# A four-stage transformer step: the loop over sequences written out, the last one without its mixer, and the causal attention's preparation split

## The chip, the cores and the metric

One core of one Trainium2 chip runs the whole program. The metric is device time in microseconds (us), from outside one execution; the time before is the median of three executions. Beside it stands one profiled execution, taken by the hardware profiler, with its own outside time and its span from the first to the last instruction. A measurement of this kernel can tell about 0.2% from no change.

## The reference

The input x has B = 4 sequences of T = 1024 tokens with D = 64 features, in float32. Five layers follow one another, four of them added to what was there:

```python
h = token_mixer(x)                                  # A: ((gate * (q k^T)) v) Wo, then a PReLU; no softmax
h = h + relative_attention(layernorm(h))            # B: 4 heads of 16, softmax, relative positions
h = h + causal_block(layernorm(h))                  # C: 4 query heads of 16, 2 key heads, rotary, causal softmax
                                                    # M: 8 SwiGLU experts of 170 hidden units, 2 per token
h = h + cosine_attention(layernorm(h))              # D: 1024 x 1024 cosines, all but the 64 largest of a row
                                                    #    set to 0 ahead of the softmax
h = h + gelu_experts(layernorm(h))                  # E: 8 experts of 256 hidden units, 2 per token
```

In the causal block, with rotary tables cos and sin:

```python
q = q * cos + rotate_half(q) * sin
k = k * cos + rotate_half(k) * sin
scores = q k^T / sqrt(16), minus infinity above the diagonal
att = softmax(scores)
```

The sequences do not depend on one another.

## The kernel before

**Loop and order.** A prologue loads the weights, splits them and runs mixer A of sequence 0. Then `with nc.Fori(0, B) as seq` runs one body four times; a pass works through B, C, M, D and E of sequence `seq`. The next sequence's mixer A is woven into the pass, so that its work stands between that of M, D and E; after the last sequence it works on a copy of the last input and nobody reads its result. The order on each of the five engines (SP for DMA issues, POOL, PE for TensorE, ACT for ScalarE, DVE for VectorE) is written out by hand, in program order, with waits on semaphores in between. At the end of a pass the engines meet, POOL clears the semaphores, they meet again (`nc.all_engine_barrier()`, line 1938), and each engine counts and jumps back (line 840).

**Two-part numbers.** Matrix products take float32 in a faster form that keeps fewer bits. An operand is therefore held as a rounded part (`hi`, written by ACT) and a remainder (`lo`, written by DVE as value minus `hi`, or by POOL for the experts' hidden units), and a product is made with both. For the causal attention and D the parts are stacked in one operand of 128 rows; the step that makes such a stack is here called a split.

**C, the causal attention.** Two query stacks (`c_queries`, heads 0 and 2 with stack 0, heads 1 and 3 with stack 1: `c_queries[hh % 2]`) and two key groups (`c_keys`, heads 0 and 1 with group 0, heads 2 and 3 with group 1: `c_keys[hh // 2]`) are prepared from three projections, k = 1 (the second query stack), k = 0 (the first) and k = 2 (the keys), in this order. Each projection comes from PE twice, as it is and with its halves turned (`project_c(k, x, ...)`, four matmuls each time). DVE multiplies one by `turn_cos` and one by `turn_sin` (lines 1682 and 1684), sums them into `work` (line 1688); ACT rounds `work` into `stack_a`; DVE makes the split (line 1666 for queries, 1671 for the two key groups). A counter `C_rope` counts DVE's steps, and others wait on its value. Meanwhile PE runs `keep_busy(14)` (line 1032), 14 matmuls that nobody reads, and waits for `C_rope` 15, the first key group, before the first scores.

After that come DVE's remainders of the values (line 1542), and then four heads of eight query chunks, 32 rows of steps in all, put in order by `attend_steps`: "S" is a chunk's scores (line 1120, with the mask of line 1123), DVE's row maximum (line 1511) and ACT's exponential (line 1295); "T" is the transposes of a block of probabilities (line 800), rounded by ACT (line 823) and split by DVE (line 829); "AV" is its product with the values (lines 811 and 814). The transposes of four chunks begin when all four have their exponentials, and scores n need the bank that exponential n - 2 has read. In head 0 the first four chunks have no transposes beside them.

**D, the threshold search.** Each of the 1024 rows needs a value above which 64 cosines lie. Rows lie in eight blocks of 128. In each of `COUNTS` = 4 rounds DVE counts the values above the threshold in `BY_VECTOR` = 3 blocks (line 1782), ACT counts in the other five by signs (line 1413); then DVE multiplies two blocks of the next mixer's scores by its gate (`gate_scores`, line 459), and makes the next threshold in small steps (lines 1787 to 1804). Meanwhile PE computes the next mixer's scores and products (`retain_tokens`).

**E, and the end of a pass.** 32 rounds of expert work, with the next mixer's output (`mix_out`, `rectified_low`, `rectified`) among the last ones; then the layer norm of the next sequence's input (`centered`, `squares_of`, a power on POOL, `first_normal` on line 505), then the last sum of `h` (line 1586) and its store.

## Time and profile before

| | |
|---|---|
| median of 3 executions | 2233.47 us |
| lowest, highest | 2231.40, 2236.28 us |
| profiled execution, from outside | 2233.54 us |
| its span | 2231.8 us |
| TensorE's mean granted clock | 0.842 of full speed |
| busy share of the span | PE 76%, DVE 70%, ACT 53%, POOL 22% |

Busy shares are means over stages with different limits; a stage's own chain of waits tells what sets its time. "PEld" is TensorE's loading of weights, which overlaps its matmuls. In the order of time, a line is one instruction or a merged run of equal ones: start, duration, engine, line of the kernel, operation, written tile <- read tiles, shapes, count, and in brackets how long its engine had been idle before it and on what it had waited. "issue" means that nothing the profile shows was waited for. An engine's own control instructions (meetings, branches) carry a q behind its name.

### The profile page before, as it was taken

How to read it: one execution, taken by the hardware profiler on the slowest of the kernel's cores; microseconds unless marked ns; L12 is line 12 of the kernel's file. 1: busy time of each engine (PE TensorE's matmuls, PEld its weight loads, DVE VectorE, ACT ScalarE, POOL GpSimd, SP SyncE). 2: the span in 40 equal slices, each digit the busy share in tenths (PEclk: the TensorE clock that was granted, in tenths of full speed). 3: DMA queues.
4: the chain of work that ended last, by engine and by line, in shares of the span. 5: the costliest groups of instructions: out<-in, count | busy, mean ns of one | idle time of the engine just before them, and what ended most of it. 6: DMA issues, size and time to landing. Idle time of an engine off the chain costs nothing. (4 is left out here: it accounts for less than half of the span.)

```text
span 2231.8 us, 23080 instructions
## 1 busy us (share of the span) xinstructions
PE 1694.1 (76%) x7720; PEld 1216.4 (55%) x7720; DVE 1572.4 (70%) x2600; ACT 1184.3 (53%) x2057; POOL 491.6 (22%) x355
## 2 busy tenths in 40 slices
PE   4589877964859977974777987797386897888468
PEld 2368655623548755651545865564254785666145
DVE  5379675786568867668557967677746896766865
ACT  3147364474726636446463745456563572744646
POOL 5220001510640000421162000060154100033107
PEclk9779888787978979877887988988787897987778
DMA  7330200020041200003014020001103211000300
GB/s 284 96 93 12 85 1 5 19 108 15 6 110 48 78 15 1 5 21 111 10 45 111 12 88 1 5 19 57 66 5 91 66 47 47 1 5 20 113 10 10
DMA packets 35177, 108.49 MB, mean 49 GB/s; under 512 B 9275, under 2 KB 17789, under 8 KB 31566
## 3 DMA queue, kind: packets, MB, share of 16 engines
q1 hardware_dynamic: 33984, 103.79, 15.0%
q10 hardware_dynamic: 1053, 3.01, 0.4%
q8 instruction: 67, 1.10, 0.2%
q14 instruction: 73, 0.59, 0.1%
HBM read 71.73 MB, written 9.31 MB: 36 GB/s over the span
## 5 line engine op out<-in xcount | busy, mean ns | idle before, releaser
L829 DVE TENSOR_TENSOR probsT<-ring,probsT 128x512 fp32r<-128x512 f32 (+3 forms) x512 | 324.4, 638 | 112.8 <-ACT probsT L823 111.7
L823 ACT ACTIVATE probsT<-ring 128x512 fp32r<-128x512 f32 (+3 forms) x512 | 285.6, 558 | 200.9 <-PE ring L800 198.5
L800 PE MATMUL ring<-columns_sb,probs 128*128 128x128 f32 x1856 | 306.4, 286 | 84.5 <-ACT probs L1430 43.3
L937 POOL TENSOR_TENSOR probsT<-probs,probsT 128x512 fp32r<-128x512 f32 x224 | 291.6, 1302 | 194.3 <-ACT probsT L1282 177.6
L800 PEld LDWEIGHTS ring<-columns_sb,probs 128*128 128x128 f32 x1856 | 227.1, 146 | 172.0 <-DVE probsT L829 50.7
L1295 ACT ACTIVATE probs<-scores,nmax 128x1024 f32<-128x1024 f32 (+7 forms) x256 | 236.7, 925 | 74.5 <-DVE nmax L1511 73.4
L1511 DVE TENSOR_REDUCE nmax<-scores 128x1 f32<-128x1024 f32 (+7 forms) x256 | 252.5, 988 | 16.5 <-PE scores L1123 10.0
L501 POOL TENSOR_TENSOR st<-st,exponents 128x8 f32<-128x8 f32 (+1 forms) x25 | 51.2, 2047 | 851.8 <-DVE st L1505 691.9
L811 PE MATMUL context<-probsT,v_pad 128*128 128x512 f32 x448 | 199.9, 446 | 0.0
L1282 ACT ACTIVATE probsT<-probs 128x512 fp32r<-128x512 f32 x224 | 141.5, 632 | 89.2 <-PE context L1162 52.6
L814 PE MATMUL context<-probsT,v_pad 128*128 128x512 f32 x448 | 170.2, 380 | 0.7 <-DVE probsT L829 0.7
L1911 DVE TENSOR_TENSOR probs<-probs,ring 128x512 f32<-128x512 f32 x128 | 86.9, 686 | 85.9 <-PE ring L1151 56.4
L1012 PE MATMUL scores<-rounded,region 128*128 128x512 f32 x320 | 135.0, 422 | 9.3 <-DVE probs L1732 5.6
L1013 PE MATMUL scores<-rounded,region 128*128 128x512 f32 x320 | 131.7, 411 | 0.0
L1032 PE MATMUL ring<-k,posw_hi 128*128 128x512 f32 x352 | 128.0, 523 | 0.0
L1158 PE MATMUL context<-probsT,region 128*128 128x512 f32 x224 | 103.2, 461 | 26.1 <-POOL probsT L937 24.9
L1413 ACT ACTIVATE unread<-probs,cut 128x1024 f16<-128x1024 f32 x80 | 90.8, 1136 | 41.0 <-DVE cut L1804 24.9
L1120 PE MATMUL scores<-q_late,q 128*128 128x512 f32 (+1 forms) x192 | 75.4, 454 | 45.2 <-ACT probs L1295 23.8
L1032 PEld LDWEIGHTS ring<-k,posw_hi 128*128 128x128 f32 x352 | 89.5, 264 | 22.3
L400 PE MATMUL context<-a_retained,f_tok 128*64 128x512 f32 x128 | 69.6, 676 | 41.8 <-DVE a_retained L459 41.8
L1162 PE MATMUL context<-probsT,region 128*128 128x512 f32 x224 | 93.9, 419 | 0.0
L972 POOL MEMSET q_late<- 64x1024 f32 x4 | 3.8, 949 | 387.4 <-PE ring L1079 387.4
(369 smaller groups left out, 3740.1 us busy)
## 6 DMA issues: line engine op xcount, KB each, us to landing
region<-kept_m_hi SPq DMA_DIRECT2D x4, 2304.0 KB, 11.6
a_gate<-in_gateT SPq DMA_DIRECT2D x16, 512.0 KB, 3.4
halves<-in_gateT SPq DMA_DIRECT2D x16, 512.0 KB, 4.4
region<-kept_e_hi SPq DMA_DIRECT2D x4, 2048.0 KB, 9.3
region<-kept_m_lo SPq DMA_DIRECT2D x4, 1536.0 KB, 6.5
q_late<-q SPq DMA_DIRECT2D x16, 256.0 KB, 4.1
region<-kept_e_lo SPq DMA_DIRECT2D x4, 1024.0 KB, 4.7
region<-region SPq DMA_DIRECT2D x12, 256.0 KB, 4.5
```

What stands on the lines that cost most here:

```text
L800: ins = nc.tensor.transpose(R[k % 2][:, chunk(a)], probs[:, x % 2, a, chunk(j)], ident[:])
L811: nc.tensor.matmul(C[x % 2][:, w:HALF], values(x, j), probsT[:, 0, m % SPLIT, w:HALF], start=(x < 2 and j == 0), stop=False, skip_group_ch ...
L814: nc.tensor.matmul(C[x % 2][:, w:HALF], values(x, j), probsT[:, 1, m % SPLIT, w:HALF], start=False, stop=(x >= self.groups - 2 and j == last),
L823: nc.scalar.activation(probsT[:, 0, m % SPLIT, w:HALF], R[k % 2][:, w:HALF], ACT.Copy)\
L829: nc.vector.tensor_tensor(probsT[:, 1, m % SPLIT, w:HALF], R[k % 2][:, w:HALF], f(probsT[:, 0, m % SPLIT, w:HALF]), ALU.subtract).then_inc ...
L937: nc.gpsimd.tensor_tensor(probsT[:, 1, n % SPLIT, :], hidden[:, n % 3, :], f(probsT[:, 0, n % SPLIT, :]), ALU.subtract)\
L1012: mm(bank, hi, x_stack[:, half(j)], start=True, stop=False)
L1013: return mm(bank, lo, x_stack[:, half(j)], start=False, stop=True)
L1032: mm(R[1][:], posw_hi[:, 0, 0:P], k1[:, half(k % 2)], start=True, stop=True)
L1282: return fn(dst, src, ACT.Copy)
L1295: fn(probs[:, g % 2, a, 0:w], att.bank("S", x, 0)[:, 0:w], ACT.Exp, bias=nmax[:, x:x + 1], accum_out=rsum[:, x:x + 1])\
L1511: v.tensor_reduce(nmax[:, n:n + 1], att.bank("S", n, 0)[:, 0:width], X, ALU.max, negate=True)\
```

## The change

1. The loop over sequences is a Python loop, so the program holds its body four times and has no counter and no jump back. `more` is false in the last one.
2. With `more` false, everything of the next mixer is left out: the input's load, its projections on PE and their rounding and splits, the gate loads, the scores, the gating, the products, the mix's way through a DMA, its output, the layer norm behind it, and POOL's last power. DVE then counts four blocks of a search round instead of three, and ACT four instead of five.
3. In the causal attention's preparation the second query stack's two products stay first, but go to tiles of their own (`halves` and the spare third one of `apart_far`). Its sum is made after the row maximum of chunk 1, its rounding stands on ACT behind the exponential of chunk 2, its split on DVE behind the row maximum of chunk 4; the second key group's split stands behind the row maximum of chunk 0. Scores begin at `C_rope` 13, the first key group; head 1 waits for 16.
4. `keep_busy(14)` becomes four times `keep_busy(4)`, each behind one more step of DVE (`C_rope` 9 to 12).

```diff
-BY_VECTOR = 3
+BY_VECTOR = {True: 3, False: 4}
...
-        with nc.Fori(0, B) as seq:
+        for seq in range(B):
+            AD.woven = more = seq < B - 1
+            by_vector_rows = BY_VECTOR[more]
...
-                        pe.wait_ge(sem("C_rope"), 7 + x)
+                        pe.wait_ge(sem("C_rope"), 6 + x)
                         project_c(2, x, [S[x][:, half(j)] for j in range(2)])
...
-                        if n == 2 * NC:
+                        if n == NC:
                             pe.wait_ge(sem("C_rope"), 16)
...
                     pe.wait_ge(sem("padded"), 7)
-                    keep_busy(14)
-                    pe.wait_ge(sem("C_rope"), 15)
+                    for n in range(9, 13):
+                        pe.wait_ge(sem("C_rope"), n)
+                        keep_busy(4)
+                    pe.wait_ge(sem("C_rope"), 13)
                     AC.tensor(pe, scores_c, lambda x, j: v_pad[:, j, x // 2, :])
...
                             if kind == "S":
                                 exponential()
                                 scored.append(x)
+                                if x in with_scores:
+                                    with_scores[x]()
...
-                    for n, k in enumerate((1, 0, 2)):
-                        act.wait_ge(sem("C_rope"), (6, 10, 14)[n])
+                    for n, k in enumerate((0, 2)):
+                        act.wait_ge(sem("C_rope"), (8, 12)[n])
                         copy(stack_a[:, k * T:(k + 1) * T], work[:]).then_inc(sem("C_rounded"), 1)
...
-                    softmax_of(AC, lambda n: (n % NC + 1) * P)
+                    def round_queries_c():
+                        act.wait_ge(sem("C_rope"), 15)
+                        copy(q2_last[:], halves[:]).then_inc(sem("C_rounded"), 1)
+                    softmax_of(AC, lambda n: (n % NC + 1) * P, {3: round_queries_c})
...
-                    order = (1, 0, 2)
-                    for n, k in enumerate(order):
...
+                    turned(0, 1, pair_1)
+                    turned(1, 0, pair)
+                    dve.wait_ge(rope, n_rope[0])
+                    rope_step(v.tensor_tensor(work[:], pair[0], pair[1], ALU.add))
+                    turned(2, 2, pair)
+                    split_queries_c(1, f(stack_a[:, 0:T]), work[:], 0)
+                    dve.wait_ge(rope, n_rope[0])
+                    rope_step(v.tensor_tensor(work[:], pair[0], pair[1], ALU.add))
+                    split_keys_c(0)
                     values_lo("C", 2 * DH, lambda hh: hh // 2)
                     for kind, x, j in AC.steps:
                         if kind == "S":
                             dve.wait_ge(AC.s("scores"), x + 1)
                             row_max(AC, x, (x % NC + 1) * P)
+                            if x == 0:
+                                split_keys_c(1)
+                            elif x == 1:
+                                rope_step(v.tensor_tensor(halves[:], pair_1[0], pair_1[1], ALU.add))
+                            elif x == 4:
+                                split_queries_c(3, f(q2_last[:]), halves[:], 1)
...
-                        for s in range(2 * k, 2 * k + 2):
-                            gate_scores(dve, next_tokens, s)
+                        if more:
+                            for s in range(2 * k, 2 * k + 2):
+                                gate_scores(dve, next_tokens, s)
...
-                    step(v.tensor_scalar(shift, shift, -1.0 / D, None, ALU.mult))
-                    step(centered())
-                    squares_of(xc[:])
-                    power(first_base(), lambda dve: experts_half("E", 1))
-                    step(first_normal())
+                    if more:
+                        step(v.tensor_scalar(shift, shift, -1.0 / D, None, ALU.mult))
+                        step(centered())
+                        squares_of(xc[:])
+                        power(first_base(), lambda dve: experts_half("E", 1))
+                        step(first_normal())
+                    else:
+                        experts_half("E", 1)
                     experts_sum("E").then_inc(sem("result"), 1)
```

`turned` makes the two products of a projection, `split_queries_c` and `split_keys_c` one split each.

## Rows read from the trace of the kernel before

**Rows 1.** The head of the profile's page.

```profile
span 2231.8 us, 23080 instructions
```

**Rows 2.** The order of time where the second sequence begins.

```profile
627.14 0.94 POOL L944 MEMSET ones_stack<- 2x1024 f32 x1 [4.13 <-POOLq L1938]
...
630.65 1.91 PE L1018 MATMUL scores<-columns_sb,sq 128*64 128x128 f32 x8 [7.48 <-issue]
```

**Rows 3.** The order of time where the loop is first entered.

```profile
93.52 0.95 POOL L944 MEMSET ones_stack<- 2x1024 f32 x1 [4.67 <-POOLq L719]
...
93.62 1.88 PE L1018 MATMUL scores<-columns_sb,sq 128*64 128x128 f32 x8 [11.33 <-PEq L719]
```

**Rows 4.** The loop's line: count, shortest/median/longest ns, first and last start.

```profile
L840 PEldq COMPARE_BRANCH  x4: 79/3536/3845, 627.0 to 2230.8; - x4
```

**Rows 5.** A DMA queue in the first and second sequence: packets, MB, share.

```profile
q8 instruction: 15, 0.25, 0.2%
...
q8 instruction: 17, 0.28, 0.2%
```

**Rows 6.** The order of time in the causal attention's preparation, first sequence.

```profile
268.53 0.63 PE L1097 MATMUL scores<-rounded,qk_hi 128*128 128x512 f32 x1
...
268.81 1.23 DVE L1688 TENSOR_TENSOR work<-cosb 128x1024 f32<-128x1024 f32 x1
...
270.14 1.23 DVE L1684 TENSOR_TENSOR cosb<-scores,turn_cos 128x1024 f32<-128x1024 f32 x1
...
272.80 0.39 PE L1097 MATMUL scores<-rounded,qk_hi 128*128 128x512 f32 x1
...
279.90 1.06 ACT L1282 ACTIVATE probsT<-work 128x1024 fp32r<-128x1024 f32 x1 [3.19 <-DVE work L1688]
280.99 2.59 DVE L1671 SCALAR_TENSOR_TENSOR q_late<-probsT,columns_sb,work 64x1024 fp32r<-64x1024 f32 x2 [1.12 <-ACT probsT L1282]
...
282.32 0.47 PE L1120 MATMUL scores<-q_late,q 128*128 128x128 f32 x1 [4.92 <-DVE q_late L1671]
...
283.61 0.89 DVE L1542 TENSOR_TENSOR v_pad<-context,v_pad 128x128 fp32r<-128x128 f32 x4
```

**Rows 7.** The order of time in head 0's rows, first sequence.

```profile
286.10 1.36 DVE L1511 TENSOR_REDUCE nmax<-scores 128x1 f32<-128x384 f32 x2 [1.07 <-PE scores L1123]
...
287.49 0.69 ACT L1295 ACTIVATE probs<-scores,nmax 128x512 f32<-128x512 f32 x1
...
288.32 1.12 PE L800 MATMUL ring<-columns_sb,probs 128*128 128x128 f32 x4
```

**Rows 8.** The order of time in D's scores and search, last sequence.

```profile
2050.14 0.79 PE L1226 MATMUL scores<-q,q_late 128*128 128x512 f32 x1 [0.25 <-DVE q_late L1757]
...
2066.32 1.15 ACT L1413 ACTIVATE unread<-probs,cut 128x1024 f16<-128x1024 f32 x1 [4.03 <-DVE cut L1773]
2066.32 1.28 DVE L1782 TENSOR_SCALAR_CACHE_REDUCE unread<-probs,cut 128x1024 f16<-128x1024 f32 x1
...
2069.93 1.22 DVE L459 TENSOR_TENSOR a_retained<-scores,a_gate 128x1024 f32<-128x1024 f32 x1
...
2072.26 0.16 DVE L1789 TENSOR_SCALAR cut<-cut 128x3 f32<-128x3 f32 x1
...
2077.13 1.22 DVE L459 TENSOR_TENSOR a_retained<-scores,a_gate 128x1024 f32<-128x1024 f32 x1
...
2080.16 0.16 DVE L1789 TENSOR_SCALAR cut<-cut 128x3 f32<-128x3 f32 x1
```

**Rows 9.** The order of time at the end of the last sequence.

```profile
2226.40 0.69 PE L1170 MATMUL scores<-columns_sb,halves 64*128 64x64 f32 x4 [0.79 <-DVE halves L1581]
...
2227.67 0.69 DVE L1586 TENSOR_TENSOR h<-h,scores 128x512 f32<-128x512 f32 x1
```

**Rows 10.** Third and fourth sequence: us; busy PE, PEld, DVE, ACT, POOL; granted clock; DMA.

```profile
1168.50:1692.40 523.90, 405.75 (x1894) 293.58 (x1893) 383.40 (x637) 289.41 (x508) 110.97 (x76) 0.86 0.13 40
1700.40:2228.40 528.00, 409.83 (x1894) 296.53 (x1893) 383.57 (x637) 289.42 (x508) 110.92 (x76) 0.85 0.13 40
```

More of the change, by code:

```diff
@@ L804, in tensor @@
                         last = 4 * (x % 2) + 3 if self.causal else NC - 1
-                        if m == 0 and self.name == "D":
+                        if m == 0 and self.name == "D" and self.woven:
                             pe.wait_ge(sem("A_mix_copied"), 2)
@@ L939, in hidden_lo @@
                                 .then_inc(sem(f"{name}_lo"), 1)
-                    for n in range(len(POWERS)):
+                    for n in range(len(POWERS) if more else GELU_POWER + 1):
                         if n == 0:
@@ L1198, in _ @@
                     sum_by_token("M")
-                    pe.wait_ge(sem("x_loaded"), 16)
-                    project_tokens(pe, "q", [C[j][:] for j in range(2)])
-                    project_tokens(pe, "k", [S[1][:, half(j)] for j in range(2)])
+                    if more:
+                        pe.wait_ge(sem("x_loaded"), 16)
+                        project_tokens(pe, "q", [C[j][:] for j in range(2)])
+                        project_tokens(pe, "k", [S[1][:, half(j)] for j in range(2)])
                     pe.wait_ge(sem("normalised"), 3)
@@ L1211, in _ @@
                     ins.then_inc(sem("D_turned_unit"), 1)
-                    value_tokens(pe)
+                    if more:
+                        value_tokens(pe)
                     pe.wait_ge(sem("D_unit_split"), 2)
@@ L1266, in _ @@
                             down("E", n - SPLIT, NG, e_down)
-                        if n in MIX_OUT_ROUNDS:
+                        if more and n in MIX_OUT_ROUNDS:
                             if n == MIX_OUT_ROUNDS[0]:
@@ L1392, in _ @@
                     experts_sum("M", NQ)
-                    round_tokens(act, next_tokens)
+                    if more:
+                        round_tokens(act, next_tokens)
                     act.wait_ge(sem("x_turned"), 4)
@@ L1400, in _ @@
                     copy(d_hi, S[0][:]).then_inc(sem("D_unit_hi"), 1)
-                    copy_values(act)
+                    if more:
+                        copy_values(act)
                     for x in range(NC):
@@ L1408, in _ @@
                         act.wait_ge(sem("D_threshold"), k + 1)
-                        for x in range(BY_VECTOR, NC):
-                            turn = (NC - BY_VECTOR) * k + x - BY_VECTOR
+                        for x in range(by_vector_rows, NC):
+                            turn = (NC - by_vector_rows) * k + x - by_vector_rows
                             if turn >= 3:
@@ L1659, in _, with split_queries_c, split_keys_c, turned @@
                     dve.wait_ge(sem("rope_loaded"), 32)
-                    def split_c(n, k):
-                        dve.wait_ge(sem("C_rounded"), n + 1)
-                        rounded_k = f(stack_a[:, k * T:(k + 1) * T])
-                        if k < 2:
-                            rope_step(v.scalar_tensor_tensor(c_queries[k], rounded_k, parts[:, 1:2], work[:],
-                                                             ALU.mult, ALU.add))
-                        else:
-                            for g in range(2):
-                                rows = slice(D * g, D * g + D)
-                                rope_step(v.scalar_tensor_tensor(c_keys[g][rows], rounded_k[rows], parts[rows, 2:3],
-                                                                 work[rows], ALU.mult, ALU.add))
-                    order = (1, 0, 2)
-                    for n, k in enumerate(order):
-                        for x, (dst, table) in enumerate(((a, turn_cos), (b, turn_sin))):
+                    def split_queries_c(n, rounded_k, summed, k):
+                        dve.wait_ge(sem("C_rounded"), n)
+                        rope_step(v.scalar_tensor_tensor(c_queries[k], rounded_k, parts[:, 1:2], summed, ALU.mult, ALU.add))
+                    def split_keys_c(g):
+                        dve.wait_ge(sem("C_rounded"), 2)
+                        rows = slice(D * g, D * g + D)
+                        rope_step(v.scalar_tensor_tensor(c_keys[g][rows], f(stack_a[:, 2 * T:3 * T])[rows], parts[rows, 2:3],
+                                                         work[rows], ALU.mult, ALU.add))
+                    def turned(n, k, dst_pair):
+                        for x, (dst, table) in enumerate(zip(dst_pair, (turn_cos, turn_sin))):
                             dve.wait_ge(sem("C_proj"), 2 * n + x + 1)
-                            if n and x == 0:
+                            if n == 2 and x == 0:
                                 dve.wait_ge(rope, n_rope[0])
@@ L1684, in _ @@
                                 rope_step(v.tensor_tensor(dst, S[x][:], table[:], ALU.mult))
-                        if n:
-                            split_c(n - 1, order[n - 1])
-                        dve.wait_ge(rope, n_rope[0])
-                        rope_step(v.tensor_tensor(work[:], a, b, ALU.add))
-                    split_c(2, 2)
+                    turned(0, 1, pair_1)
[7 more added lines that the diff above has]
+                    split_keys_c(0)
                     values_lo("C", 2 * DH, lambda hh: hh // 2)
@@ L1777, in _ @@
                         now, after, of_now, of_before = threshold[k % 2], threshold[(k + 1) % 2], inverse[k % 2], inverse[(k + 1) % 2]
-                        for n in range(BY_VECTOR):
-                            turn = BY_VECTOR * k + n
+                        for n in range(by_vector_rows):
+                            turn = by_vector_rows * k + n
                             if turn >= 3:
```

67 lines of the change are left out of this document (37 added, 30 removed).

## Prediction

> **What bounds the kernel now.** I read the page's head for the span (2231.8 us [rows 1]; the execution took 2233.54 us from outside, the median of the three runs is 2233.47, so what I take off the profiled execution comes off the median). The page's chain of waits breaks off 6 us before the end, so I went by stages: the busy table with one window for each sequence, then the order of time around the four places that the diff touches.
>
> No engine is the bound of a whole sequence: in 528 us TensorE is busy 410 and VectorE 384 [rows 10]. Each stage is a chain that hops between engines. The reader should also see in [rows 10] that the third and the fourth pass of the same code, with the same 1894 matmuls and the same VectorE time, differ by 4.1 us (523.9 and 528.0): only TensorE's busy time (405.8 and 409.8) and its granted clock (0.86 and 0.85) differ. That is a price for luck with the clock, and I need it for the range.
>
> **Change 1: the sequences written out.** At the end of a pass all engines meet, POOL clears semaphores, all meet again, then each engine compares its counter and jumps back. In the order of time, POOL starts the second pass at 627.14, but TensorE only at 630.65, 3.51 us later, idle with no releaser ("issue") [rows 2]. At the first entry, which needs no jump, the two start 0.10 us apart (93.52 and 93.62) [rows 3]. The source view of the loop's line says where the rest is: of TensorE's four compare-and-branch instructions the one that isn't taken lasts 79 ns, and the median is 3536, the longest 3845 [rows 4]. The three taken ones sum to 2 x 3.536 + 3.845 = 10.9 us (a median of four is the mean of the middle two). TensorE's first work, the turn of `xn`, releases ScalarE's `fm`, and everything else follows it, so all of it is on the path; SP and POOL, which start early now, only lose a lead (first entry: the same start, no lead needed).
>
> Written out, no branch is left there; the clearing and the meetings stay. Lower bound: 3 x (3.51 - 0.10) = 10.2. Upper: counters and register moves go too, under 0.4 a boundary by my estimate from POOL's share, so 12. I take **-10.9**.
>
> The Trainium skill prices a compare-and-branch at about 108 ns (Advanced Engine Details and Errata, Control Flow Timing). By that figure the three would be worth 0.3 us and the sum below would end 10.6 higher; the row shows 3.4 to 3.8 when taken, so the row decides.
>
> **Change 2: the causal attention's preparation.** First the chain up to the first scores, in sequence 1. Today VectorE turns query stack 2 (two products, one sum), then stack 1, then the keys; each sum goes to ScalarE for rounding and returns for a split. The sum of stack 2 starts at 268.81 (1.23); the rounding of the keys at 279.90 (1.06); the two key splits at 280.99 (2.59 for two, 1.3 each); scores begin at 282.32, right behind the first of them [rows 6]. After the change the sum and the split of stack 2 leave this chain: 1.23 + 1.3 = 2.5. Not all of that is won, since TensorE is late next. The first product of stack 1 then needs the projection that ends at 268.53 + 0.63 = 269.16, not 268.8. Two products (1.23 each, overlapping to 2.4) end at 271.6, the sum at 272.85; the key products need the projection that ends at 272.80 + 0.39 = 273.2, and end at 275.6. Split 1.3, sum 1.2, rounding 1.1, split 1.3: 280.5. So scores start **1.8 earlier**.
>
> Then what was moved comes back into head 0's loop. VectorE's values (0.89, today from 283.61 [rows 6]) follow the one key split instead of two, so the first row maximum is at 281.4 instead of 284.5: 3 us ahead. Behind it stands the second key split (1.3), behind the second maximum the sum of stack 2 (1.2), so, with 0.3 for each of the two short maxima (an estimate: the wider two that follow take 1.36 together), the third starts at about 284.5, against 286.10 today [rows 7], a lead of 1.6. With 0.55 for it and 0.7 for ScalarE's exponential of row 2 (row 3, a third wider, takes 0.69), that exponential ends at about 285.8, then comes the new rounding (1.06) ahead of the exponential of row 3, at 286.9 instead of 287.49. That one holds the transposes (288.32, right behind it [rows 7]) on which the rest of the loop hangs, so a lead of **0.6** leaves this place. The last split of stack 2 (1.3, after the fifth maximum) lies in VectorE's wait for the transposes' rounding; if that cover were gone it would cost the 1.3. TensorE now waits for that split before head 1, with all of head 1 queued behind; but its first scores come after three more rows of head 0, so I count nothing.
>
> The filling matmuls, 14 in one go before and 4 x 4 now, each four behind one VectorE step, end about 1.4 us before the first scores: nothing is queued behind them that could have started. They fill the 4.92 us in which TensorE idles today [rows 6]. They may hold the clock in head 0; as scores and row maxima are sparse there, I count nothing for it.
>
> Bounds for a sequence: if all four moved steps lay on the rows' chain, 3 x 1.3 + 1.06 = 4.9 against the 3 us of lead: 1.9 lost. If none did, 1.8 won. I take 0.6, four times: **-2.4**.
>
> **Change 3: the last sequence without the woven mixer.** Most of what goes is hidden: projections and values on TensorE lie before scores that start at 2050.14, 0.25 idle behind a VectorE split [rows 8], so there is at most that 0.25; gate loads, the mix's copy and the mix's output matmuls run beside longer work (POOL's rounding remainders in the last stage); were that cover less than it looks, they could only add to the win. What isn't hidden is in the threshold search: VectorE counts three rows (3.61 for three, 2066.32 to 2069.93) and then gates two blocks of mixer scores before its small steps: 2069.93 to 2072.26, then 2077.13 to 2080.16 with a wait in it [rows 8]; the other two rounds are taken as the first. That is 2.3 + 3.0 + 2.3 + 2.3 = 9.9 us. In its place stands one more counted row, 1.2 a round, and a short wait for its sum: 5.1. ScalarE's sign rows go from five to four: 4 x 1.15 = 4.6 [rows 8], under VectorE's 4.9, so VectorE sets the round. I take **-4.8** (4 to 6).
>
> TensorE waits for the search and the masking before the transposes that follow, mixer or not, so I take its clock there as the same.
>
> At the very end, the last sum of `h` starts at 2227.67 behind the normalisation of a sequence that isn't there; its transposes start at 2226.40 and take 0.69 [rows 9]. It can start at 2227.1: **-0.55**.
>
> **Sum.** 10.9 + 2.4 + 4.8 + 0.55 = 18.65; 2233.54 - 18.65 = 2214.9, so 2215.
>
> **The rivals.** They are priced from the same sum.
>
> (a) The clock falls more kindly. All stages shift in time, and the fill keeps TensorE busier ahead of the scores. If the other three passes run like the third, 3 x 4.1 [rows 10] come off: 2203; half of it 2209. For: it happened to one of four. Against: nothing in the change makes it happen. 0.13.
>
> (b) The causal stage gives back what it wins: the moved steps hold up the rows, 1.9 lost in each of four instead of 0.6 won: +10, 2225. For: they stand between row maxima on the engine whose maxima release the exponentials. Against: VectorE waits between those rows today. 0.11.
>
> (c) The change doesn't do what it says: the engines pay for new code at the boundary without a jump as well, so 10.9 shrinks to 0.3: 2225.5. Against: the first entry, where all start together [rows 3]. The Trainium skill's branch price (named above) would also leave 0.3, for another reason. 0.05.
>
> (d) The other side: supply of instructions. Written out, each engine's code is four times as long and no part of it comes twice. If streams now stalled for each block of code, the place would be every engine's queue; one queue takes 15 and 17 packets in the first two sequences [rows 5]. Slower than 2238 needs 23 us, 0.36 for each of some 64 packets, which is the point from which it decides; at 0.6 it would be 2253. Against: the second pass brought the code again, as many packets as the first and two more, so the loop saved no traffic. 0.03.
>
> The Trainium skill says that prefetch runs straight on and that a taken branch out of the window waits for a DMA (Runtime: NRT & Kernel Launch, Instruction fetch mechanics). By that rule the row of the taken branches is such a wait, and (d) does not occur.
>
> **How the numbers follow.** My forecast 0.64, of its own range 2209 to 2220 (terms 10.2 to 12, 0 to 5, 4 to 6, and a clock worth 3 either way); (a) 0.13, (b) 0.11, (c) 0.05, (d) 0.03, others 0.04. The range reaches to (b) and takes in the near half of (a): 2206 to 2225, with the far half of (a), (c), (d) and the others left out, 0.19. A measurement of this kernel can tell about 0.2%, 4.5 us: faster is my forecast with (a), (b) and (c), 0.93; (d) and half of the others slower, 0.05; the other half, 0.02, the same.
>
> **What would show it.** TensorE starting with POOL at each boundary; causal scores 1.8 us nearer to the stage's start, and the transposes of head 0 about 0.6; a search of some 25 us instead of 30 in the last sequence only, with VectorE ending each round; the last `h` right behind its transposes. Idle "issue" time in the middle of sequences 2 to 4, or at the new boundaries, would prove me wrong by (d) or (c); row maxima of head 0 late against today, by (b).

## The result, and the profile after

The changed kernel took 2202.55 us (median of 4, 2200.97 to 2205.30) against 2232.43 us before (median of 4, 2231.15 to 2236.28): a ratio of 0.9865, 95% interval 0.9848 to 0.9882. The direction was forecast, the size not: 2215 was forecast, with 2206 as the lower end. The medians differ by 29.9 us; the profiled executions, from which the stages below are read, by 32.6 us in their spans, against my sum of 18.65.

The head of the page after, with the two queues that bring instructions (packets, MB, share):

```profile
span 2199.2 us, 22761 instructions
...
q8 instruction: 60, 0.98, 0.2%
q14 instruction: 64, 0.52, 0.1%
```

The order of time where the second pass begins, which answers to [rows 2]:

```profile
621.23 0.94 POOL L950 MEMSET ones_stack<- 2x1024 f32 x1 [3.59 <-POOLq L1975]
...
621.27 1.89 PE L1024 MATMUL scores<-columns_sb,sq 128*64 128x128 f32 x8 [3.47 <-PEq L1975]
```

TensorE starts 0.04 us behind GpSimd instead of 3.51, and its releaser is the meeting (line 1975), no longer "issue". The loop's line with its four branches [rows 4] is gone. The two instruction queues moved 60 and 64 packets, before 67 and 73. On TensorE, VectorE, ScalarE and GpSimd idle time of over 0.9 us with "issue" stands in two places of the four passes alone: at VectorE's branch in the first and the third, of which more below. So no stalls for more code, as rival (d) would have them, are seen.

The order of time in the causal preparation and in head 0, first sequence, which answers to [rows 6, 7]:

```profile
261.28 1.28 DVE L1679 SCALAR_TENSOR_TENSOR rounded<-scores,projections_sb,rounded 64x1024 fp32r<-64x1024 f32 x1 [1.77 <-ACT rounded L1362]
...
273.84 4.69 PE L1038 MATMUL ring<-k,posw_hi 128*128 128x512 f32 x16 [0.48 <-DVE cosb L1705]
...
277.31 1.06 ACT L1293 ACTIVATE probsT<-work 128x1024 fp32r<-128x1024 f32 x1 [3.62 <-DVE work L1714]
278.40 1.28 DVE L1692 SCALAR_TENSOR_TENSOR q_late<-probsT,columns_sb,work 64x1024 fp32r<-64x1024 f32 x1 [1.13 <-ACT probsT L1293]
...
279.73 0.33 PE L1126 MATMUL scores<-q_late,q 128*128 128x128 f32 x1 [1.21 <-DVE q_late L1692]
...
282.47 1.23 DVE L1724 TENSOR_TENSOR halves<-halves,spare 128x1024 f32<-128x1024 f32 x1
...
284.77 1.05 ACT L1293 ACTIVATE q_last<-halves 128x1024 fp32r<-128x1024 f32 x1
...
285.72 0.67 ACT L1306 ACTIVATE probs<-scores,nmax 128x512 f32<-128x512 f32 x1
...
286.54 1.12 PE L800 MATMUL ring<-columns_sb,probs 128*128 128x128 f32 x4 [0.58 <-ACT probs L1306]
286.74 1.28 DVE L1686 SCALAR_TENSOR_TENSOR q<-q_last,columns_sb,halves 128x1024 fp32r<-128x1024 f32 x1
```

From the stage's first VectorE step (line 1679; 262.28 before) the scores stand 18.45 us away instead of 20.04, and head 0's transposes 25.26 instead of 26.04: 1.6 and 0.8 us nearer. In the other three passes it is 1.8 to 1.9 and 0.9 to 1.1.

One round of the last search, and the end, which answer to [rows 8, 9]:

```profile
2041.76 1.15 ACT L1434 ACTIVATE unread<-probs,cut 128x1024 f16<-128x1024 f32 x1 [4.05 <-DVE cut L1806]
...
2045.36 1.27 DVE L1815 TENSOR_SCALAR_CACHE_REDUCE unread<-probs,cut 128x1024 f16<-128x1024 f32 x1
...
2047.94 1.28 DVE L1815 TENSOR_SCALAR_CACHE_REDUCE unread<-probs,cut 128x1024 f16<-128x1024 f32 x1
...
2194.70 0.69 PE L1178 MATMUL scores<-columns_sb,halves 64*128 64x64 f32 x4 [0.79 <-DVE halves L1603]
...
2195.42 0.69 DVE L1608 TENSOR_TENSOR h<-h,scores 128x512 f32<-128x512 f32 x1 [0.78 <-PE scores L1178]
```

VectorE's fourth row ends the counting, the round is 6.18 us long (7.20 before), and the last `h` follows its transposes after 0.72 us instead of 1.27.

Where the time went, as sums over the passes of the two profiled executions. Each stretch runs from the start of one named instruction to that of another. "Verdict" is VectorE's last reduction ahead of its branch (line 1880 of the changed kernel).

| stretch | before | after | difference | my term |
|---|---|---|---|---|
| GpSimd's first to TensorE's first, three boundaries | 10.7 | 0.1 | -10.5 | -10.9 |
| last `h` to GpSimd's first, three boundaries | 10.0 | 8.5 | -1.5 | in the upper bound |
| causal stage's first step to its first scores | 80.2 | 73.0 | -7.2 | -7.2 |
| first to last causal scores | 233.4 | 243.1 | +9.7 | +4.8 |
| last causal scores to the experts' first Silu | 124.1 | 116.4 | -7.6 | 0 |
| first Silu to D's scores | 292.2 | 288.5 | -3.7 | 0 |
| D's search, all of it in the last pass but 0.2 | 121.2 | 116.4 | -4.8 | -4.8 |
| D's verdict to its first sparse row | 15.5 | 11.5 | -4.0 | none |
| sparse rows to the last `h` | 420.9 | 417.7 | -3.2 | -0.55 |
| all else (0.9 more in the prologue, the rest less) | | | +0.3 | 0 |

Two places without a term of mine stand out. First, the stretch from the last causal scores to the first Silu, here called the preparation of the experts M. Busy times and clock in stretches of one pass each (us; busy PE, PEld, DVE, ACT, POOL; granted clock; DMA, GB/s): before, second pass and third pass, first the causal scores, then the preparation of M.

```profile
818.34:876.84 58.50, 48.11 (x268) 34.15 (x269) 43.09 (x75) 40.85 (x100) 0.00 (x0) 0.88 0.00 1
1354.95:1412.81 57.86, 46.72 (x269) 33.20 (x270) 42.97 (x75) 40.81 (x100) 0.00 (x0) 0.91 0.00 1
...
876.84:908.49 31.65, 25.52 (x123) 19.76 (x123) 15.58 (x32) 11.31 (x19) 2.59 (x2) 0.77 0.03 9
1412.81:1441.93 29.12, 21.92 (x121) 16.94 (x121) 15.58 (x32) 11.31 (x20) 2.60 (x2) 0.91 0.03 10
```

The same of after, second pass:

```profile
809.19:869.90 60.71, 49.50 (x268) 35.64 (x269) 45.32 (x77) 41.72 (x101) 0.00 (x0) 0.86 0.00 1
...
869.90:899.02 29.12, 21.94 (x120) 17.23 (x120) 15.54 (x32) 11.25 (x19) 2.59 (x2) 0.90 0.04 10
```

With the same work, the preparation of M took 31.65 us at a clock of 0.77 to 0.78 in three passes before and 29.12 at 0.91 in the third; after, all four take 29.1 at 0.90 to 0.91. The causal scores pay for it: 0.88 becomes 0.86. The first transposes of head 0's second four chunks, before and after, second pass:

```profile
832.76 0.66 PE L800 MATMUL ring<-columns_sb,probs 128*128 128x128 f32 x4 [0.48 <-ACT probs L1295]
...
824.42 1.12 PE L800 MATMUL ring<-columns_sb,probs 128*128 128x128 f32 x4 [0.48 <-ACT probs L1306]
```

The four took 0.66 us (high level, 2.4 GHz) before and 1.12 (low level, 1.2 GHz) after. They stand among head 1's first scores, and the expectations below call them head 1's first transposes; they are head 0's. In the trace's record of the granted clock, the low stretch in head 0 ended 14.0 to 14.2 us behind the first causal scores in three passes before and 9.9 in the third, but 19.3 to 19.7 in all passes after. So the third pass of before and the passes after are not the same case, though M's preparation is equally short in them.

Second, VectorE's branch behind the search. If the search has missed a row, a repair is run; on these inputs it never is, and the branch jumps over it. The order of time on VectorE before, first pass, around this branch:

```profile
514.80 0.15 DVE L1848 TENSOR_SCALAR repeat<-scores 1x1 int32<-1x1 f32 x1 [0.28 <-PE scores L1221]
518.46 1.28 DVE L1852 SCALAR_TENSOR_TENSOR probs<-probs,cut 128x1024 f32<-128x1024 f32 x1 [3.51 <-issue]
```

The same after, first and second pass:

```profile
510.92 0.14 DVE L1882 TENSOR_SCALAR repeat<-scores 1x1 int32<-1x1 f32 x1 [0.28 <-PE scores L1232]
514.83 1.28 DVE L1886 SCALAR_TENSOR_TENSOR probs<-probs,cut 128x1024 f32<-128x1024 f32 x1 [3.77 <-issue]
...
1040.25 0.14 DVE L1882 TENSOR_SCALAR repeat<-scores 1x1 int32<-1x1 f32 x1 [0.28 <-PE scores L1232]
1041.36 4.87 DVE L1886 SCALAR_TENSOR_TENSOR probs<-probs,cut 128x1024 f32<-128x1024 f32 x4 [0.96 <-DVE repeat L1882]
```

VectorE stands idle 3.77 us in the first pass, 0.96 in the second; the third is like the first and the fourth like the second. Before, all four waited, 3.18 to 3.51 us.

### The profile page after: what moved, and what is told of

Read it like the earlier page. It is cut to its first block and busy times, and to the rows that moved or that the text cites. A ratio compares the mean times of both kernels' runs of the same rounds, so it can differ in the third digit from the quotient of the medians.

```text
span 2199.2 us, 22761 instructions
## 1 busy us (share of the span) xinstructions
PE 1663.0 (76%) x7624; PEld 1200.0 (55%) x7624; DVE 1559.2 (71%) x2588; ACT 1172.8 (53%) x2042; POOL 489.8 (22%) x354
## 5 line engine op out<-in xcount | busy, mean ns | idle before, releaser
L800 PE MATMUL ring<-columns_sb,probs 128*128 128x128 f32 x1856 | 313.2, 291 | 81.0 <-ACT probs L1452 39.2
L800 PEld LDWEIGHTS ring<-columns_sb,probs 128*128 128x128 f32 x1856 | 232.1, 149 | 168.1 <-DVE probsT L829 47.1
L811 PE MATMUL context<-probsT,v_pad 128*128 128x512 f32 x448 | 202.8, 453 | 0.0
L814 PE MATMUL context<-probsT,v_pad 128*128 128x512 f32 x448 | 171.8, 384 | 0.7 <-DVE probsT L829 0.7
L1434 ACT ACTIVATE unread<-probs,cut 128x1024 f16<-128x1024 f32 x76 | 86.3, 1136 | 40.6 <-DVE cut L1838 24.5
L1038 PEld LDWEIGHTS ring<-k,posw_hi 128*128 128x128 f32 x360 | 88.3, 258 | 29.2 <-issue 3.6
L814 PEld LDWEIGHTS context<-probsT,v_pad 128*128 128x128 f32 x448 | 88.7, 198 | 3.9 <-DVE probsT L829 3.1
```

The source lines that it names most:

```text
L800: ins = nc.tensor.transpose(R[k % 2][:, chunk(a)], probs[:, x % 2, a, chunk(j)], ident[:])
L811: nc.tensor.matmul(C[x % 2][:, w:HALF], values(x, j), probsT[:, 0, m % SPLIT, w:HALF], start=(x < 2 and j == 0), stop=False, skip_group_ch ...
L814: nc.tensor.matmul(C[x % 2][:, w:HALF], values(x, j), probsT[:, 1, m % SPLIT, w:HALF], start=False, stop=(x >= self.groups - 2 and j == last),
L1038: mm(R[1][:], posw_hi[:, 0, 0:P], k1[:, half(k % 2)], start=True, stop=True)
```

## The experiments

The theory that I began with: the parts add up, the fill in four parts moves the clock, and the place of the code sets the price of VectorE's branch. The main rivals: the clock falls by luck wherever the program is cut; not the fill but the earlier scores move it; the branch's price belongs to the pass. Where the expectations give 30.3 and 27.8 us for the preparation of M, they count it to the load of ScalarE's table just ahead of the first Silu; in the measure used here these are 31.6 and 29.1.

**1. The loop written out, alone.**

```diff
-        with nc.Fori(0, B) as seq:
+        for seq in range(B):
```

> The loop written out and nothing else (the mixer stays woven into all four passes, the causal attention's order and its fill stay). Theory (the parts add up, the clock follows the work ahead of it): TensorE starts with GpSimd at each boundary, 3.4 to 3.8 us less three times, and 0.5 us less three times ahead of it, together 12 us; the low clock starts 3 us ahead of the first causal scores in each pass as before and the experts' preparation keeps its 30.3 us in at least three passes. VectorE's branch behind the search takes 3.8 us from the check to the first sparse row where its target has to be fetched and 1.6 us where it does not: 2220 us with four slow ones, 2.3 less for each quick one. Rival (the clock falls anew wherever the program is cut differently): the experts' preparation falls to 27.8 us in several passes here too, so 2213 us or less.

2214.83 us (6 runs, 2201.99 to 2217.92) against 2234.39 before; ratio 0.9903 (0.9879 to 0.9927). The boundaries gave 10.5 and 1.5 us as expected. The branch was quick in the second and fourth pass (3.8 became 1.55), as in the changed kernel: 4.5 us, which comes with the writing out alone. With two quick branches the time is what the theory would have. But the preparation of M fell to 29.2 to 29.3 us in three passes, with no causal change at all: on this the rival was right. The executions differ by 16 us.

**2. The changed kernel with the causal attention as it was.** The last sequence has no mixer, and lines 1096 to 1136, 1363 to 1375 and 1671 to 1726 are those of before.

```diff
-                        pe.wait_ge(sem("C_rope"), 6 + x)
+                        pe.wait_ge(sem("C_rope"), 7 + x)
...
+                    order = (1, 0, 2)
+                    for n, k in enumerate(order):
```

> The changed kernel with the causal attention as it was (order of preparation, fill of 14 in one go). Theory: the written-out kernel less 4.6 us for the last search and about 0.5 us at the end: 2215 us with VectorE's branch slow four times, 2.3 less for each quick one; the experts' preparation 30.3 us in at least three passes. Rival (the experts' preparation is shorter without the causal change): 27.8 us there in all passes, 2208 us or less.

2209.62 us (6 runs, 2199.07 to 2216.58), ratio 0.9887 (0.9863 to 0.9912). The last search took 25.67 us against 30.23 in experiment 1: 4.6. The preparation of M took 31.64 us in two passes, 29.6 and 29.2 in two: between theory and rival.

**3. The causal change with its fill, alone, in the loop and with the mixer everywhere.** The kernel before with the diff's hunks on `C_rope`, `keep_busy`, `softmax_of` and `split_c`.

```diff
-                    softmax_of(AC, lambda n: (n % NC + 1) * P)
+                    softmax_of(AC, lambda n: (n % NC + 1) * P, {3: round_queries_c})
```

> The causal change with its fill in four parts alone, in the loop as it was, mixer in all passes. Theory (the fill decides where the low clock lies): first causal scores 1.6 to 1.9 us earlier, then 2.2 to 2.4 us more until the last causal scores because the low clock lies on head 1's first transposes, and 2.5 us less in the experts' preparation in three passes: 9 us off in all, 2223 us. Rival (the clock came from the other parts of the change): only the 0.8 us of preparation stay, 2229 us, with the experts' preparation at 30.3 us in three passes.

2221.79 us (5 runs, 2218.22 to 2222.94), ratio 0.9943 (0.9926 to 0.9959), 12.6 off. The preparation of M took 29.1 to 29.4 us in all passes, and the branch was slow in all four. The 12.6, the 19.6 of experiment 1 and the 5.2 of experiment 2 over it make 37, more than the 30 to 31 of the whole: part of the first two is the same gain in the experts' preparation. The time is the theory's, but its reason fell with the next experiment.

**4. The changed kernel with the fill in one go.**

```diff
-                    for n in range(9, 13):
-                        pe.wait_ge(sem("C_rope"), n)
-                        keep_busy(4)
+                    keep_busy(14)
```

> The changed kernel with the fill of 14 in one go as before, everything else as changed. Theory (the fill decides where the low clock lies): the low clock starts ahead of the first causal scores again; head 1's first transposes run at the high clock (1.4 us won in each pass), the experts' preparation is back at 30.3 us in three or four passes (2.5 lost in each): 2206 to 2210 us. Rival (the earlier scores decide, not the fill): low clock and stages as in the changed kernel, 2202 us.

2203.34 us (4 runs, 2200.48 to 2204.90). From the causal stage's first step to D's scores it took 180.2 to 180.4 us in each pass, the changed kernel 179.7 to 180.6. My theory of the fill fell.

**5. The old order with the fill in four parts.** Experiment 2 with this:

```diff
-                    keep_busy(14)
+                    for n in range(11, 15):
+                        pe.wait_ge(sem("C_rope"), n)
+                        keep_busy(4)
```

> The changed kernel with the causal attention's preparation in the order of before, but with the fill in four parts, each behind one of VectorE's last steps ahead of the scores. Theory (the fill does nothing by itself): time and stages as with the old order and the fill in one go, 2205 to 2216 us, with the experts' preparation at 31.6 us in half of the passes. Rival (the fill in parts keeps the clock up): the low clock starts behind the first scores, the experts' preparation takes 29.1 us in all passes, 2206 us or less.

2205.52 us (4 runs, 2201.70 to 2210.48), ratio 0.9879 (0.9850 to 0.9908). The causal scores took 57.4 to 59.2 us (experiment 2: 58.5 to 59.7), but the preparation of M 34.6, 29.4, 33.3 and 30.2: what the fill wins in one stage is lost in the next. The profiled execution was the slowest of the four.

**6. More fill, in head 0.** A function called behind each row's scores:

```diff
+                        if fill:
+                            fill(x)
...
+                              fill=lambda x: keep_busy({1: 2, 2: 3, 3: 2, 4: 1}.get(x, 0)))
```

> The changed kernel with eight more matmuls that nobody reads in TensorE's idle time behind the scores of rows 1 to 4 of head 0 (2, 3, 2 and 1). Theory (what TensorE does in head 0 decides where the low clock ends in the causal stage): the low clock there ends well before 19 us behind the first scores or does not start, head 1's first transposes run at the high clock (1.12 us for four becomes 0.66), and first to last causal scores take 58 to 59.5 us instead of 60.8: 2194 to 2199 us if the experts' preparation keeps its 29.1 us; if that goes back to 31.6 with it, 2202 to 2206. Rival (it changes nothing, as the fill ahead of the scores changed nothing): low clock and stages as in the changed kernel, 2202 us, or a few tenths more a pass where the fill holds up a row's scores.

2208.36 us (5 runs, 2197.05 to 2210.62), above both forecasts and no gain on the changed kernel; the profiled execution was the fastest of the five. In the first and third pass the clock never fell in the causal scores, the transposes named above took 0.66 us, and the preparation of M paid. The two stretches in the first pass:

```profile
275.50:333.71 58.21, 45.99 (x277) 32.23 (x278) 45.11 (x77) 41.71 (x101) 0.00 (x0) 1.00 0.00 1
...
333.71:364.19 30.48, 24.35 (x125) 18.65 (x124) 15.53 (x32) 11.24 (x20) 2.59 (x2) 0.83 0.03 10
```

2.7 us less than after in the one (60.89), 1.4 more in the other (29.11), and 0.9 more up to D's scores: 0.4 is left of 2.7. Over all four passes, from the causal stage to D's scores, nothing is left: 721.2 us against 721.0.

**7. The scores later, the order as changed.**

```diff
                     pe.wait_ge(sem("C_rope"), 13)
+                    keep_busy(6)
```

> The changed kernel with six more matmuls that nobody reads on TensorE ahead of the first causal scores, so that they start some 1.8 us later, as in the kernel before, while the preparation's order stays as changed. Theory (what the stages' moments against the clock are decides the experts' preparation, not the order itself): the experts' preparation is back at 31.6 us in two passes or more, and the time is 4 times 1.8 and 3 to 7 us more: 2211 to 2217 us. Rival (the order of preparation decides, wherever the scores start): 29.1 us in nearly all passes, and the time 2205 to 2210 us, as part of the 1.8 us is hidden behind VectorE.

2211.74 us (6 runs, 2204.28 to 2215.80), ratio 0.9916 (0.9894 to 0.9939). M's preparation took 29.1, 30.0, 31.6 and 33.3. Third pass, causal scores and preparation:

```profile
1332.13:1391.38 59.25, 47.58 (x271) 33.69 (x270) 44.66 (x73) 41.79 (x101) 0.00 (x0) 0.91 0.00 1
...
1391.38:1423.01 31.63, 25.51 (x123) 19.76 (x123) 15.53 (x32) 11.25 (x20) 2.59 (x2) 0.77 0.03 9
```

With the new order and late scores the 31.6 us are back, in one pass, and 33.3 in another: the order alone does not keep the preparation short. That the moment of the scores decides is likely, but not shown. They came 1.2 to 1.5 us later in three passes and 0.5 in one, instead of the 1.8 aimed at, and the edit also changes what TensorE does ahead of them.

**8. The changed kernel again.**

> The changed kernel once more, beside the next three on one chip: 2200 to 2206 us. Every theory expects VectorE's branch behind the search to be slow in the first and third pass and quick in the second and fourth (from the check's verdict to the first sparse row 3.8 to 4.4 us and 1.6 us), the low clock in the causal stage to end 19 to 20 us behind the first scores in every pass, and the experts' preparation to take 29.1 us in every pass.

2202.98 us (5 runs, 2200.93 to 2208.90). The branch came out as expected. The clock did not: in the first and fourth pass its low stretch in the causal stage ended sooner (11.2 and 12.9 us behind the first scores, 19.3 to 19.5 in the others), and the preparation of M took 31.3 and 33.0. So the short preparation is likely with this code, not certain.

**9. VectorE's stream of instructions shifted by 64.**

```diff
+                    if seq == 0:
+                        for _ in range(128):
+                            dve.wait_ge(sem("C_rope"), 1)
                     for n in range(NC):
                         dve.wait_ge(AD.s("scores_used"), n + 1)
```

> The changed kernel with 64 control instructions on VectorE (128 waits that are long met, two in one instruction) in the first pass ahead of the branch, where VectorE waits anyway. The stretch from one pass's branch to the next one's is 966 instructions, and 966 is seven packets of 128 and 70: places within a packet alternate between two values. Theory (the place of the branch in the stream of instructions decides whether its target is at hand): first and third pass quick (1.6 us), second and fourth slow (about 3.8): the pattern turned round, time within 3 us of the changed kernel. Rival (something of the passes themselves, such as what else is moved by DMA then): slow in the first and third as before.

2202.57 us (4 runs, 2199.92 to 2203.72). The order of time around the branch, first and second pass:

```profile
510.73 0.15 DVE L1885 TENSOR_SCALAR repeat<-scores 1x1 int32<-1x1 f32 x1 [0.28 <-PE scores L1232]
512.10 1.28 DVE L1889 SCALAR_TENSOR_TENSOR probs<-probs,cut 128x1024 f32<-128x1024 f32 x1 [1.22 <-issue]
...
1036.88 0.15 DVE L1885 TENSOR_SCALAR repeat<-scores 1x1 int32<-1x1 f32 x1 [0.28 <-PE scores L1232]
1040.25 1.28 DVE L1889 SCALAR_TENSOR_TENSOR probs<-probs,cut 128x1024 f32<-128x1024 f32 x1 [3.22 <-issue]
```

From verdict to first sparse row 1.8, 3.8, 1.5 and 3.9 us: the pattern is turned round. The place in the stream decides. The DMA queue q14 fits a wait for instructions. In all 28 slow passes of the twelve profiled executions with the branch as it was, VectorE's work begins 2.8 to 3.1 us behind the branch instruction, and a packet of 8192 bytes of instructions starts in between, after 1.0 to 1.3 us. In the 20 quick passes the work begins after 0.6 us, and the first such packet of q14 starts only behind that, after 1.1 to 1.5.

**10. The branch turned round.**

```diff
-                    with dve.If(dve.value_load(repeat[0:1, 0:1]) != 0):
+                    with dve.If(dve.value_load(repeat[0:1, 0:1]) == 0):
+                        for n in range(SPARSE_FIRST):
+                            only_chosen(n)
+                    with dve.Else():
...
-                    with dve.Else():
-                        for n in range(SPARSE_FIRST):
-                            only_chosen(n)
```

> The changed kernel with VectorE's branch turned round: the usual case stands first, right behind the branch, which is then not taken, and the repair of rows that the search missed (never run on these inputs) stands behind it and is jumped over later, when VectorE waits for the first transposes. Theory (the price is a taken branch on the path): 1.6 us or less from the check to the first sparse row in all four passes, so 2.8 + 2.3 us off, 2197 to 2198 us, and the later jump shows as VectorE's idle time there, under the 1.8 us that it waits anyway or little over. Rival (the jump only moves): the first remainder of probabilities comes up to 2.7 us later in all passes and nothing is won or some us are lost: 2202 us or more.

2195.33 us (5 runs, 2194.82 to 2198.67), ratio to before 0.9840 (0.9821 to 0.9859); 7.6 less than the changed kernel beside it, 6.4 of them at the branch in the profiled executions. The order of time on VectorE:

```profile
511.58 0.15 DVE L1882 TENSOR_SCALAR repeat<-scores 1x1 int32<-1x1 f32 x1 [0.28 <-PE scores L1232]
512.47 6.07 DVE L1886 SCALAR_TENSOR_TENSOR probs<-probs,cut 128x1024 f32<-128x1024 f32 x5 [0.75 <-DVE repeat L1882]
520.36 0.69 DVE L829 TENSOR_TENSOR probsT<-ring,probsT 128x512 fp32r<-128x512 f32 x1 [1.82 <-ACT probsT L823]
```

1.1 to 1.3 us from verdict to sparse row in all passes, and the first remainder is still released by ScalarE after 1.82 us of idle time, as in the changed kernel: the jump now runs while VectorE works through five rows, and costs nothing. This version beats both kernels.

**11. The same edit in the kernel before.**

> The kernel before with VectorE's branch turned round and nothing else. Theory (a taken branch on the path costs 2.6 us there, and in the loop its place in the stream is the same in each pass, so all four passes pay): 1.1 to 1.5 us from the check's verdict to the first sparse row in all passes instead of 3.8 to 4.1: four times 2.6, so 10 us less than before, 2221 to 2224 us. Rival (given back by the clock or by the jump behind it): less than 5 us.

2217.40 us (6 runs, 2212.00 to 2220.25), ratio 0.9934 (0.9909 to 0.9958). Verdict to sparse row fell by 2.7 us in each pass, 10.8 together. The profiled executions differ by 17.0; besides the branch 4.2 less lie between the causal stage's first step and D's scores, 2.5 less behind the sparse rows, and 0.5 more elsewhere, all in stages that the edit doesn't touch.

**12. Three rows by VectorE in the last search too.**

```diff
-BY_VECTOR = {True: 3, False: 4}
+BY_VECTOR = {True: 3, False: 3}
```

> The changed kernel with VectorE counting three blocks and ScalarE five in the last pass too. Theory (in the last search VectorE sets the round with four rows, and ScalarE with five would set it): ScalarE's five sign rows need about 1.15 us each, 5.8 a round against 4.9, so the last search takes 27 to 29 us instead of 25.7 and the time is 1 to 3 us more, 2204 to 2206 us. Rival (three rows leave VectorE earlier and ScalarE is not late): 24 to 25 us.

2205.79 us (4 runs, 2203.79 to 2209.84). The last search took 28.88 us instead of 25.67: ScalarE's five rows set the round, so four by VectorE are worth 3.2 us.

**The clock, over all runs.** From the causal stage's first step to D's scores, in us, pass by pass:

| kernel | 1 | 2 | 3 | 4 |
|---|---|---|---|---|
| before | 183.5 | 183.5 | 179.2 | 183.5 |
| written out (1) | 182.3 | 181.4 | 181.3 | 180.9 |
| causal stage as it was (2) | 183.4 | 183.3 | 180.8 | 181.3 |
| the same, fill in parts (5) | 184.5 | 181.0 | 183.4 | 181.1 |
| branch turned, in the loop (11) | 179.8 | 179.4 | 183.6 | 182.8 |
| changed kernel | 180.6 | 180.3 | 180.3 | 179.7 |
| changed kernel again (8) | 179.9 | 180.4 | 180.3 | 183.8 |
| scores late (7) | 179.9 | 179.6 | 183.7 | 183.6 |

The old order is over 182 in 10 of 20 passes, mean 182.0. The new order with early scores (the changed kernel and experiments 3, 4, 6, 8, 9, 10 and 12) is over 182 in 2 of 32, mean 180.4. That is 1.6 us a pass, 6.4 in all, as much as the medians of experiments 2 and 4 differ (6.3). The passes of one execution hang together, so sums are the safer measure: 719.8 to 724.4 us in the eight executions of the new order, 725.6 to 730.0 in the five of the old, 726.8 in experiment 7.

The granted clock sorts the passes. In 32 of all 56 the low stretch of head 0 ended late, 17.5 to 19.7 us behind the first causal scores. In each of these the causal scores took 59.2 to 60.9 us and the preparation of M 29.1 to 29.6. In the other 24 it ended by 14.6 us or there was none; there the causal scores took 57.4 to 59.3 us and the preparation anything from 29.1 to 34.6. The late end came in 26 of the 32 passes of the new order with early scores, in 6 of the 20 of the old, in none of the 4 with late scores.

## Why the prediction was wrong

**The boundaries: right.** 12.1 us, 10.5 of it in the branch, against 10.9 with a bound of 12. Experiment 1 gives the same alone. The Trainium skill says that a taken branch whose target is out of the window that is held waits for a fetch (Runtime: NRT & Kernel Launch, Instruction fetch mechanics). The trace agrees: the written-out passes begin without such a wait.

**The causal chain: right.** Scores 1.6 to 1.95 us earlier (1.8 forecast), transposes 0.8 to 1.1 (0.6). With the low clock ending late in both, five passes of the old order (experiments 1 and 2) took 79.7 to 79.8 us from the stage's first step to the last scores, the changed kernel 78.8 to 79.3: 0.4 to 1.0 us a pass.

**The last search and the end: right.** 4.6 us against 4.8, with VectorE setting the round (experiment 12); the last `h` 0.55 earlier.

**The clock from the causal scores to D's: wrong.** The step that failed put the clock at nothing in the sum, with 3 us either way in the range: "I count nothing for it" of head 0, and "nothing in the change makes it happen" of the other passes. From the causal stage to D's scores the change gave 8.8 us instead of 2.4, so 6.4 came without a term. The new order with its earlier scores makes the late end of the low stretch likely, as the counts and sums above show: the causal scores took some 2.3 us longer with it, and M's preparation 2.5 less. In all executions together the new order is worth 6.4 us there, 1.6 to 4 of it by the chain; the rest of the 8.8 is luck of the two profiled executions. Rival (a) had the place but not the reason: the fill in four parts does not do it (experiments 4 and 5). Nor do the passes now run like the third pass of before, whose low stretch ended early.

**VectorE's other branch: left out.** "Written out, no branch is left there" spoke of the loop's jumps alone. Each pass also has a taken branch on VectorE, on the path, and I gave it no term: 4.0 us in the sum. The row of before shows 3.51 us idle with "issue" and I did not price it. In rival (d) I thought of the supply of instructions only as a loss, and named idle "issue" time as its sign; the sign is there, but it stood there before as well and became less. The branch instruction itself lasts only 62 to 73 ns: its price stands behind it, as idle time. By the Trainium skill's rule named above such a branch waits for a fetch where its target is out of the held window. Experiment 9 agrees (1.8 and 3.8 us change places), and so do the packets on q14.

The misses add up: 6.4 for the clock and its stretch, 4.0 for the branch, 2.7 for the last stage, 1.2 for the boundaries, less 0.3, are the 14 us between 18.65 and 32.6. That the median came out at 2203, the price of rival (a), is luck: (a) wanted 12.3 us from the clock.

**What stays open.** 2.7 us of the 3.2 in the last stage have no cause that a run shows; the same stretch takes 102.7 to 106 us a pass in the other executions, so they may be chance. Why the low clock ends where it does is not shown; experiment 7 changes both the moment of the scores and TensorE's work ahead of them. Executions of one code differ by up to 17.5 us in experiment 2 and 13.6 in experiment 6, more than the order of the causal stage is worth.

## What to carry to other kernels

Look for idle time with "issue" behind any taken branch: write the usual case first, so that the jump comes while the engine has work queued, and don't count on a place in the stream that the next edit moves. Where the trace shows equal passes of unequal length by clock alone, a change that shifts them can change how often each length comes, so give it a term with both ends; and measure a stage together with those behind it, since a low stretch avoided in one came back in the next.

## What was not expected of the hardware

The same taken branch cost 3.8 us or 1.55 from verdict to work, by nothing but 64 instructions ahead of it; not taken, 1.1. Eight filling matmuls kept the clock at 1.00 through the whole of the causal scores in two of four passes, and the stage behind fell to 0.83. Where the low stretch of head 0 lasted until 17.5 to 19.7 us behind the first scores, M's preparation was short, 29.1 to 29.6 us, in 32 of 32 passes. Where it ended sooner, it was so in 4 of 24.
